# Cross-attention with a folded key projection: low halves of the keys on another engine and earlier, and another order in the first tile

## The diff under test

The six low pieces of the first batch's keys are all made on GpSimd, and the semaphore `a_lo_first` goes. For the later batches the splitting begins with two pieces after the first of the batch's steps and has one after each of the next four, on ScalarE and on GpSimd; before, the six pieces had a step each, and GpSimd's last one came one step later than now. In the first tile TensorE transposes one bank, computes the last bank of the next tile's scores, and then transposes the other two; the mix waits for the values in two stages; VectorE evicts two banks of the first values itself instead of one, and ScalarE's evictions are in another order. In the preparation the splits of keys and of W_O stand in another order on ScalarE and GpSimd. `mask` has another address.

```diff
--- before.py
+++ after.py
@@ -111,6 +111,7 @@
         vo_pairs = sb("vo_pairs", [P, B * ND, (NJ + 1) * PW], F32R)
         vo_cells = vo_pairs[:, :, PW:].rearrange("p a (j n) -> p a j n", n=PW)
         vo_all = over("vo_all", [P, B * ND, (NJ + 1) * PW], "vo_pair")
+        mask = sb("mask", [P, LK], F32)
         room_base["pt0"] = next_address()
         pt = [sb(f"pt{i}", [P, 2, NC, P], F32R) for i in range(2)]
         ctx_t = pt[1][:, :, 0:ND * 3, :].rearrange("p s (c a) n -> p s c (a n)", c=ND)
@@ -157,7 +157,7 @@
         a_made, a_stored = sem("a_made"), [sem(f"a_stored{e}") for e in range(2)]
         w_made, w_stored = sem("w_made"), [sem(f"w_stored{e}") for e in range(2)]
 
-        a_hi, a_lo, a_lo_first = sem("a_hi"), sem("a_lo"), sem("a_lo_first")
+        a_hi, a_lo = sem("a_hi"), sem("a_lo")
         vo_made, vo_hi, vo_hi_dve, vo_lo = (sem(n) for n in ("vo_made", "vo_hi", "vo_hi_dve", "vo_lo"))
         masked = sem("masked")
 
@@ -378,10 +378,7 @@
 
                 lo, hi = bank_cols(s)
                 if first:
-                    if s < 2:
-                        pe.wait_ge(a_lo_first, ND * (s + 1))
-                    else:
-                        pe.wait_ge(a_lo, ND)
+                    pe.wait_ge(a_lo, ND * (s + 1))
                     w_stored_wait(NF - len(ring) + S_RING[s])
                 else:
                     pe.wait_ge(exped, NS * (n - 1) + s + 1)
@@ -392,9 +389,9 @@
                                             start=(i == 0), stop=(i == len(pairs) - 1))
                 last.then_inc(scored, 1)
 
-            def turn(n, par, after_vo=None, very_last=False):
-
-                for j in range(NT):
+            def turn(n, par, banks=range(NT), after_vo=None, very_last=False):
+
+                for j in banks:
                     if very_last:
                         pe.wait_ge(scaled, NS * n + 1)
                         pe.wait_ge(scaled_dve, NEEDS[j])
@@ -409,12 +406,14 @@
                         last = nc.tensor.transpose(t_bank[j][:, i * P:(i + 1) * P], key_chunk(probs[par], c), ident[:])
                     last.then_inc(turned, 1)
 
-            def mix(n, par):
+            def mix(n, par, after_vo=None):
 
                 work = [(c, HI, m) for c in range(NC) for m in (HI, LO)] + [(c, LO, HI) for c in range(NC)]
                 for i, (c, s, m) in enumerate(work):
                     if c % 4 == 0 and m == HI:
                         pe.wait_ge(pt_hi if s == HI else pt_lo, NT * n + c // 4 + 1)
+                    if after_vo is not None and m == HI and s == HI and c in (0, 2 * (NV - 1)):
+                        pe.wait_ge(vo_lo, after_vo + (NV if c else NV - 1))
                     last = nc.tensor.matmul(o_bank[par][:, 0:D], pt[par][:, s, c, :], vo[:, m, c, :],
                                             start=(i == 0), stop=(i == len(work) - 1))
                 last.then_inc(mixed, 1)
@@ -426,20 +425,31 @@
                     pe.wait_ge(xt_lo, n + 2)
                     scores_bank(n + 1, 1 - par, 0, b)
                     scores_bank(n + 1, 1 - par, 1, b)
-                turn(n, par, after_vo, very_last=not with_scores)
+                turn(n, par, after_vo=after_vo, very_last=not with_scores)
                 if with_scores:
                     scores_bank(n + 1, 1 - par, 2, b)
-                if after_vo is not None:
-                    pe.wait_ge(vo_lo, after_vo + NV)
-                mix(n, par)
+                mix(n, par, after_vo)
+
+            def first_step():
+
+                pe.wait_ge(xt_lo, 2)
+                scores_bank(1, 1, 0, 0)
+                scores_bank(1, 1, 1, 0)
+                turn(0, 0, banks=range(1), after_vo=0)
+                scores_bank(1, 1, 2, 0)
+                turn(0, 0, banks=range(1, NT), after_vo=0)
+                mix(0, 0, after_vo=0)
 
             def batch(b, last):
-                step(4 * b, 0, b, after_vo=NV * b)
+                if b == 0:
+                    first_step()
+                else:
+                    step(4 * b, 0, b, after_vo=NV * b)
                 with pe.Fori(0, 3) as i:
                     step(4 * b + i, 1, b)
                     step(4 * b + i + 1, 0, b)
                 if not last:
-                    pe.wait_ge(a_lo, NA * (b + 1) + ND)
+                    pe.wait_ge(a_lo, NA * (b + 2))
                 step(4 * b + 3, 1, b + 1, with_scores=not last)
                 if not last:
                     vo_banks(b + 1)
@@ -499,8 +509,8 @@
                                                 ACT.Exp, bias=neg_max[:, par, h:h + 1], accum_out=exp_sum[:, par, h:h + 1])
                 last.then_inc(exped, 1)
 
-            def turned_hi(n, par):
-                for j in range(NT):
+            def turned_hi(n, par, banks=range(NT)):
+                for j in banks:
                     act.wait_ge(turned, NT * n + j + 1)
                     dst = pt[par][:, HI, 4 * j:4 * j + T_CHUNKS[j], :].rearrange("p c n -> p (c n)")
                     nc.scalar.activation(dst, t_bank[j][:, 0:T_CHUNKS[j] * P], ACT.Copy).then_inc(pt_hi, 1)
@@ -519,25 +529,28 @@
 
             def batch(b, last):
 
-                step(T * b, 0)
-                with act.Fori(0, 3 if last else 2) as i:
-                    step(T * b + 2 * i + 1, 1)
-                    if not last:
-                        a_piece_hi(b + 1, i, 0)
-                    step(T * b + 2 * i + 2, 0)
-                    if not last:
-                        a_piece_hi(b + 1, i, 1)
                 if last:
+                    with act.Fori(0, 3) as i:
+                        step(T * b + 2 * i + 1, 1)
+                        step(T * b + 2 * i + 2, 0)
                     turned_hi(T * b + T - 1, 1)
                     return
-                step(T * b + T - 3, 1)
+                step(T * b + 1, 1)
+                a_piece_hi(b + 1, 0, 0)
+                a_piece_hi(b + 1, 1, 0)
+                step(T * b + 2, 0)
+                a_piece_hi(b + 1, 0, 1)
+                step(T * b + 3, 1)
+                a_piece_hi(b + 1, 1, 1)
+                step(T * b + 4, 0)
                 a_piece_hi(b + 1, 0, 2)
-                step(T * b + T - 2, 0)
+                step(T * b + 5, 1)
                 a_piece_hi(b + 1, 1, 2)
-                step(T * b + T - 1, 1)
+                step(T * b + 6, 0)
+                step(T * b + 7, 1)
                 for g in range(1, NV):
                     vo_bank_hi(b + 1, g)
-
+                step(T * (b + 1), 0)
 
             def keys_hi(j):
                 act.wait_ge(k_made, j + 1)
@@ -599,29 +612,37 @@
             wv_hi_quarter(2)
             a_pieces_hi(0)
             values_hi(0)
-            a_pieces_hi(1)
             values_hi(1)
             wv_hi_quarter(3)
             values_hi(2)
-            a_pieces_hi(2)
+            wo_hi_quarter(0)
             values_hi(3)
-            wo_hi_quarter(0)
+            a_pieces_hi(1)
             values_hi(4)
             values_hi(5)
             wo_hi_quarter(1)
             values_hi(6)
             values_hi(7)
+            w_stores(0)
             wo_hi_quarter(2)
-            w_stores(0)
             w_stores(1)
+            w_stores(2)
             wo_hi_quarter(3)
-            for j in range(2, NJ):
+            w_stores(3)
+            w_stores(4)
+            a_pieces_hi(2)
+            for j in range(5, NJ):
                 w_stores(j)
-            exp_bank(0, 0, 0)
-            exp_bank(0, 0, 1)
-            exp_bank(0, 0, 2)
-            for g in range(1, NV):
-                vo_bank_hi(0, g)
+            for s in range(NS):
+                exp_bank(0, 0, s)
+            vo_bank_hi(0, 2)
+            vo_bank_hi(0, 3)
+            turned_hi(0, 0, range(1))
+            vo_bank_hi(0, 4)
+            exp_bank(1, 1, 0)
+            turned_hi(0, 0, range(1, NT))
+            exp_bank(1, 1, 1)
+            exp_bank(1, 1, 2)
             with act.Fori(0, B - 1) as b:
                 batch(b, False)
             batch(B - 1, True)
@@ -685,11 +706,6 @@
                 dve.wait_ge(w_made, i + 1)
                 nc.vector.tensor_copy(w_rows_of(c, j, 1),
                                       ring[i % len(ring)][:, 0:KB].rearrange("p (b k) -> p b k", k=LK)).then_inc(w_stored[1], 1)
-
-            def a_piece_lo(b, c, s, done):
-
-                dve.wait_ge(a_hi, NA * b + done)
-                minus_hi(a_piece(b, LO, c, s), a_raw_piece(b, c, s), a_piece(b, HI, c, s)).then_inc(a_lo_first, 1)
 
             def max_bank(n, par, s, b=None):
 
@@ -747,17 +763,20 @@
                 nc.vector.scalar_tensor_tensor(o_tile[par][:], zg_last[:], rstd[:], beta[:],
                                                ALU.mult, ALU.add).then_inc(last_ready, 1)
 
-            def vo_first_bank(b):
-
-                dve.wait_ge(vo_made, NV * b + 1)
-                nc.vector.tensor_copy(vo[:, HI, 0:2, :].rearrange("p c n -> p (c n)"), t_bank[0][:]).then_inc(vo_hi_dve, 1)
-                vo_bank_lo(b, 0)
```

(81 more changed lines are left out.)

## The computation

```python
Qh = (Q @ W_Q).reshape(B, Lq, H, D_K).transpose(0, 2, 1, 3)      # Q = x: 4 x 1024 x 256
Kh = (K @ W_K).reshape(B, Lk, H, D_K).transpose(0, 2, 1, 3)      # K = V = ctx: 4 x 77 x 256
Vh = (V @ W_V).reshape(B, Lk, H, D_V).transpose(0, 2, 1, 3)
scores = jnp.einsum('bhqd,bhkd->bhqk', Qh, Kh) / jnp.sqrt(jnp.float32(D_K))
scores = scores + jnp.triu(jnp.full((Lq, Lk), NEG_INF), k=1)
attn = jax.nn.softmax(scores, axis=-1)
ctx = jnp.einsum('bhqk,bhkd->bhqd', attn, Vh).transpose(0, 2, 1, 3).reshape(B, Lq, H * D_V)
x = Q + ctx @ W_O
mu = jnp.mean(x, axis=-1, keepdims=True)
var = jnp.mean(jnp.square(x - mu), axis=-1, keepdims=True)
return (x - mu) * jax.lax.rsqrt(var + LN_EPS) * ln_gamma + ln_beta
```

## Baseline

| | |
|---|---|
| median of 3 runs | 319.84 us |
| profiled execution: its own time, its span | 320.87 us, 319.1 us |
| mean granted TensorE clock | 0.985 |
| TensorE busy | 303.5 us, 95% |
| ScalarE busy | 248.2 us, 78% |
| VectorE busy | 211.6 us, 66% |
| GpSimd busy | 211.0 us, 66% |
| chain that ended last | PE 80%, ACT 10%, DVE 4%, issue 2%, POOL 2%, DMA 1% |

### Its profile

The page is one execution under the profiler, slowest core; times in us unless marked ns, Lnnn a source line. Parts: engine busy times, 40 slices in busy tenths (PEclk is TensorE's granted clock), DMA queues, the critical chain, the costliest instruction groups (busy, mean ns, idle before and its releaser), DMA issues.

```text
span 319.1 us, 8051 instructions
## 1 busy us (share of the span) xinstructions
PE 303.5 (95%) x2244; PEld 290.2 (91%) x2244; DVE 211.6 (66%) x545; ACT 248.2 (78%) x1228; POOL 211.0 (66%) x327
## 2 busy tenths in 40 slices
PE   7999989999996999999997999999997999999993
PEld 7999979999996999999996999999996999999993
DVE  3889887666662896666662786666664976666673
ACT  4999798888884788888884788888884787777780
POOL 1667344787886547787885557787884666666654
PEclk9999999999998999999998999999999999999998
DMA  7930001111110011111111101111111101111101
GB/s 223 345 131 4 2 0 35 51 49 49 49 50 34 18 49 51 49 49 49 49 49 35 52 14 51 49 49 49 49 49 49 51 23 62 49 49 33 35 33 35
DMA packets 18756, 17.62 MB, mean 55 GB/s; under 512 B 1840, under 2 KB 18736, under 8 KB 18736
## 3 DMA queue, kind: packets, MB, share of 16 engines
q1 hardware_dynamic: 18736, 17.36, 17.6%
HBM read 13.16 MB, written 4.19 MB: 54 GB/s over the span
## 4 chain that ended last, share of the span: by engine, by line
PE 80%; ACT 10%; DVE 4%; issue 2%; POOL 2%; DMA 1%; POOLq 0%; SPq 0%; DVEq 0%; ACTq 0%
PE o_bank L418 32%; PE s_bank L390 31%; PE t_bank L409 10%; ACT probs L498 6%; DVE a_all L679 2%; DMA raw_k<-in_L_xattn_W_K_dram 1%; PE t_bank L374 1%; ACT a_room L491 1%; ACT pt L506 1%; POOL a_room L939 1%; PE s_bank L298 1%; PE t_bank L327 1%; PE o_bank L374 1%; DVE neg_max L703 1%; PE t_bank L298 1%
## 5 line engine op out<-in xcount | busy, mean ns | idle before, releaser
L498 ACT ACTIVATE probs<-s_bank,neg_max 128x77 f32<-128x77 f32 x512 | 159.5, 371 | 55.3 <-DVE neg_max L703 55.1
L880 POOL TENSOR_TENSOR probs<-probs,inv_sum 128x462 f32<-128x462 f32 (+1 forms) x94 | 85.6, 923 | 72.4 <-DVE inv_sum L708 72.4
L390 PE MATMUL s_bank<-a_room,xt 128*128 128x462 f32 (+1 forms) x576 | 124.1, 361 | 7.0 <-POOL a_room L939 7.0
L498 ACT ACTIVATION_READ_ACCUMULATOR probs<-s_bank,neg_max 128x1 f32 x512 | 128.9, 252 | 0.0
L418 PEld LDWEIGHTS o_bank<-vo_room,pt 128*128 128x128 f32 x960 | 118.0, 188 | 2.4 <-DVE vo_room L636 0.9
L418 PE MATMUL o_bank<-vo_room,pt 128*128 128x256 f32 x960 | 119.2, 281 | 0.6 <-ACT pt L506 0.6
L390 PEld LDWEIGHTS s_bank<-a_room,xt 128*128 128x128 f32 x576 | 96.9, 192 | 13.6 <-POOL a_room L939 7.6
L703 DVE TENSOR_REDUCE neg_max<-s_bank 128x6 f32<-128x462 f32 (+1 forms) x96 | 55.7, 580 | 22.6 <-PE s_bank L390 22.1
L708 DVE RECIPROCAL inv_sum<-exp_sum 128x6 f32<-128x6 f32 (+1 forms) x96 | 17.6, 183 | 53.7 <-ACT probs L498 53.5
L636 DVE TENSOR_TENSOR pt<-t_bank,pt 128x512 fp32r<-128x512 f32 (+1 forms) x96 | 51.6, 592 | 0.3 <-ACT pt L506 0.3
L506 ACT ACTIVATE pt<-t_bank 128x512 fp32r<-128x512 f32 (+1 forms) x96 | 44.0, 544 | 1.9 <-PE t_bank L409 1.7
(11 more groups left out here) (95 smaller groups left out, 246.5 us busy)
## 6 DMA issues: line engine op xcount, KB each, us to landing
xt_raw<-in_x_t_dram SPq DMA_DIRECT2D x32, 128.0 KB, 2.0
x_res<-in_x_dram SPq DMA_DIRECT2D x32, 128.0 KB, 2.0
out_dram<-o_tile SPq DMA_DIRECT2D x32, 128.0 KB, 1.7
raw_k<-in_L_xattn_W_K_dram SPq DMA_DIRECT2D x4, 256.0 KB, 4.6
raw_q<-in_W_Q_t_dram SPq DMA_DIRECT2D x4, 256.0 KB, 5.9
raw_v<-in_L_xattn_W_V_dram SPq DMA_DIRECT2D x4, 256.0 KB, 6.4
raw_o<-in_L_xattn_W_O_dram SPq DMA_DIRECT2D x4, 256.0 KB, 7.4
ctx_raw<-in_ctx_t_dram SPq DMA_DIRECT2D x1, 308.0 KB, 4.1
```

Source lines behind the costliest of these rows:

```text
L390: last = nc.tensor.matmul(s_bank[s][:, 0:hi - lo], xt[par][:, st, c, :], a_rows[:, bass.ds(a_slot(b, mv) * ND + c, 1), lo:hi].rearrange("p ...
L498: last = nc.scalar.activation(probs[par][:, h * LK:(h + 1) * LK], s_bank[s][:, (h - h0) * LK:(h - h0 + 1) * LK], ACT.Exp, bias=neg_max[:, ...
L880: nc.gpsimd.tensor_tensor(view, view, inv_sum[:, par, h0:h1].unsqueeze(2).to_broadcast([P, h1 - h0, LK]), ALU.mult).then_inc(scaled, 1)
```

## Measured

Faster: a run takes 3.7% less time than it did.

The changed kernel takes 308.22 us (median of 4 runs, 307.43 to 308.41), the kernel before 319.72 us on the same occasions (4 runs, 319.47 to 320.27). The ratio is 0.9633, with a 95% interval of 0.9612 to 0.9655: 11.5 us less. The profiled execution after took 308.41 us, with a span of 306.3 us and a mean granted clock of 0.997.

What follows compares the result with a forecast made beforehand. TensorE was taken as the limit from the second step on, busy 8.03 of 8.03 us. Gains of 7.0 + 3.6 + 0.9 less 0.9 gave 10.6 us, so 309.2 us, between 307.4 and 311.8.

Steps and rivals of the forecast that it cites:

- The wait goes whole: At three batch passages, TensorE's wait for GpSimd's last low key piece, 7.0 us in all, vanishes with the piece a step earlier.
- The slow stretches behind the waits are the clock's: After the waits, slow score banks and transposes blamed on a clock falling with idle time: 1.76 + 1.18 + 0.67 = 3.6 us return.
- The first tile's new order brings 0.9 us: First tile's stage: scores between transposes and an eviction moved to VectorE fill most of TensorE's 1.1 us gap, counted as 0.9.
- The preparation brings nothing: Preparation: two key pieces leave VectorE, off the path there, and ScalarE's and GpSimd's work only changes order; counted as nothing.
- A new wait of 0.3 us in each passage: At passages, without 2.4 us of grace, ScalarE's exponentials and evictions come later against TensorE: about 0.3 us each, 0.9 lost.

Runs made afterwards that it cites:

- the first tile's part alone: Changed kernel with later batches' key pieces put back where they were on ScalarE and GpSimd, first tile and preparation as changed: 317.21 us against 319.86, ratio 0.9906.

## Afterwards

### Why the prediction came out right, and where its terms were off

The forecast was 309.2 us in a range of 307.4 to 311.8; the kernel takes 308.22. The main cause is the one it named: TensorE had stood still at each of the three passages to the next batch, 7.0 us in all, for the last of six low halves of the keys (each piece of the keys is split into a rounded high half, by ScalarE, and the rest, the low half, by GpSimd), which GpSimd made only behind the norm and the scaling of its step (ScalarE's high half of that piece was late too). With that piece a step earlier on both engines TensorE has no such wait. A passage is the last step of a batch, the transposes of the next batch's values and that batch's first step. Moving the later batches' pieces alone gave 309.83 us against 319.86, 10.0 us; moving only the last piece gave 309.63 us. So this one piece's place is the main cause. Each passage fell from 22.4, 22.4 and 20.8 us to 18.2.

- "The wait goes whole", 7.0 us: right. The piece is now ready 5.6 us before it is wanted.
- "The slow stretches behind the waits are the clock's", 3.6 us: right in size, but not all of it the clock's. Behind two of the three waits the granted clock was 0.50 of full speed, the 1.2 GHz of its two levels, for a part of the stretch; behind the third it stayed at 1.00, which is 2.4 GHz, after an equally long wait. The Trainium skill, "TensorE: Matmul & The Clock Gate", "The HAM clock gate", has the two levels and says that the hardware's look at TensorE's activity runs free of the kernel, so that the moment of a change varies from run to run. The traces agree as far as they go: in one execution of the kernel before the clock fell behind two waits of 2.4 and 2.3 us and not behind the third of 2.3, and over its runs the mean granted clock lay between 0.985 and 0.995. With the gap filled by 19 idle transposes and the piece as late as ever, the kernel took 317.38 us against 319.86, and the clock stayed full behind all three waits: 2.5 us for the clock. The forecast took the whole difference of rows (two banks of scores in 3.88 and 3.30 us against 2.12) for the clock; 0.3 us of each comes from starting after a wait, as the filled kernel shows (2.40 us at full clock). That part returned too, since the waits went, and it returned behind the third wait as well, where the forecast counted nothing. In the profiled execution of the kernel before it was 3.1 us for the clock and 0.8 for the three starts, 3.9 in all; by the medians it is 2.5 and 0.8.
- "The first tile's new order brings 0.9 us": right. The first mix starts 1.7 us earlier, since no time of TensorE's is lost up to it (10.03 us busy of 10.03), but by the end of the second step 0.9 us are left of it: TensorE's transposes of the second tile wait for GpSimd's scaling, and that for ScalarE's exponentials through VectorE's reciprocals.
- "The preparation brings nothing": right in the two profiles, where the first scores start at 35.15 us in both.
- "A new wait of 0.3 us in each passage", 0.9 us: wrong. This is the step that failed. It reasoned that masks, exponentials and evictions had needed the 2.4 us of grace that the wait gave them. A passage now lasts 18.20 us and TensorE is busy for 18.20 of them, and with only the pieces moved and the first tile as before it is the same (18.23 of 18.23). VectorE has 15.0 and ScalarE 14.5 us of work in that time, and in the first 10.2 us of it, the last step with the values' transposes, 8.5 and 7.2. My reading is that the values' transposes, 2.18 us of TensorE's time, give both the room in which the masks are made up for; no run took them away to show it.
- Missing in the sum: 0.9 us from an address, a part of the change for which the forecast counted nothing. The mask's allocation, moved ahead of the tiles, shifts them by 320 bytes, and a step in mid batch takes 7.99 us instead of 8.03. With this one line moved in the kernel before, no instruction changed, the step was 7.99 us and the kernel took 318.25 us against 319.94 (0.8 more than the steps give, which isn't settled). With it moved back in the changed kernel the step was 8.03 us again. The time rose by 0.4 us only. In the profiled execution TensorE's first products went 0.8 us quicker, for a reason that isn't shown; from the first scores on it was 1.05 us longer.

By the profiles the sum is 10.95 for the passages (7.0 for the wait, 0.8 for the starts after it, 3.1 for the clock), 0.90 for the first two steps, 0.89 for the addresses in the other steps and 0.06 at the end, 12.8 us of span. The forecast's 10.6 was the same sum with a cost of 0.9 that didn't come, without the 0.9 of the addresses and without the start after the third wait: 2.2 us too little. That it lay within 1.0 us of the measured time is in part luck. It took its rows from an execution of 320.87 us, in which the clock fell twice, and subtracted them from a median of 319.84; the medians differ by only 11.5 us.

### What to carry to other kernels

When one engine is busy in every step but for a rare wait, look in the releasing engine's order of work for what stands ahead of the item waited for, and in the order of the engine that feeds it: moving one piece, 0.5 us on ScalarE and 1.1 us on GpSimd, by a step was worth 10.2 us, and all the rest of the change about 1.3. Count a wait of TensorE with what follows it, but count the clock by its granted level in each stretch and not by the slow rows, and not for every wait. Subtract from the time of the execution that was profiled, or ask how far it lies from the median. Before you charge a new wait for lost grace, add up the other engines' work over the whole stretch up to the next slack, not over the one step.

### What the runs showed of the hardware

- A wait of 2.3 to 2.5 us sometimes takes TensorE's clock from 2.4 to 1.2 GHz (granted clock 0.50) and sometimes not. Behind nine such waits in three profiled executions it fell four times (twice in the kernel before, once with the first tile's part alone, once with the mask's address alone), at a cost of 1.5 to 1.6 us each; with the gap filled it fell behind none of three.
- After a wait two banks of scores (12 matmuls) took 2.38 to 2.40 us at a granted clock of 1.00, against 2.12 in an undisturbed step: some 0.3 us for starting again. With the filling, after 0.3 us of idle time, it was the same. The matmuls aren't slower: undisturbed, the same 12 last 2.37 us in the timeline and start 0.24 us before the ones ahead of them end.
- Moving the stationary operands (`pt`, `xt`) by 320 bytes in each partition, with the moving ones (`vo_room`, `a_room`) where they were and the instructions unchanged, shortened a set of 30 matmuls with 256 columns from 3.56 to 3.53 us, and a step from 8.03 to 7.99. It was so in mid batch in all three kernels that had the new address and in all five that had the old one. Other tiles moved with them, and the mask itself. Which of them does it, and by what mechanism, wasn't tried.
